# Eight-core state-space block: idle products on TensorE at the start, operands left in PSUM, the last norm as two VectorE operations, and small projections signalled per block

### What is the reference?

```python
# x: (2, 4096, 256); 8 heads of 64, state of 128
xn = layernorm(x)
z, xBC, dt = split(xn @ W_in, [512, 1280])
dt = softplus(dt + dt_bias)
xBC = silu(causal_conv4(xBC, conv_w, conv_b))
xi, B, C = split(xBC, [512, 640])
y = ssd(xi * dt, -exp(A_log) * dt, B, C) + D * xi      # scan over the sequence
y = y * silu(z)
y = y * rsqrt(mean(y * y) + 1e-5) * rms_w
h = xn + y @ W_out
attn = (h - mean(h)) * rsqrt(var(h) + 1e-5) * ln_g + ln_b
return x + attn + tanh(xn @ W1 @ W2 @ W3 + bias)
```

### What was edited?

Eighteen products of zeros are put into TensorE's list ahead of and between the first steps. `x_times_dt` reads PSUM and not the copy in SBUF; the sum of `y` stays in PSUM and the gate multiplies it from there. The last norm becomes two VectorE operations per block, and the steps on GpSimd and ScalarE that did it go. The addition in the softplus goes from VectorE to GpSimd. The projection of the step sizes signals per block. The lists of all engines are ordered anew around this.

```diff
+            def warm(i):                                   # TensorE
+                pe.wait_ge(blank_made, 1)
+                for _ in range(WARM):                      # WARM = 3
+                    mul(st_bank[:, :], blank[:, 0:P], blank[:, :], start=True, stop=True)
...
+            warm(0)
+            warm(1)
             transpose_x(0, 0)
             transpose_x(0, 1)
-            dt_project(0)
+            warm(2)
+            warm(3)
+            dt_project(0, 0)
+            dt_project(0, 1)
+            warm(4)
+            dt_project(0, 2)
+            warm(5)
             f_inner()
...
+            def softplus_den(k):                           # GpSimd, was VectorE
+                m = blocks_of(k) * H
+                pool.wait_ge(ee_done, k + 1)
+                if k >= 1:
+                    pool.wait_ge(rc_done, k)
+                g.tensor_scalar(den[:, 0:m], ee[:, 0:m], 1.0, 2.0, ALU.mult, ALU.add).then_inc(den_done, 1)
...
-                v.tensor_tensor(heads(xdt[:, b % 2]), heads(xr[:, b % 2]), per_head(dts[:, k % RING, j * H:(j + 1) * H]), ALU.mult)\
+                v.tensor_tensor(heads(xdt[:, b % 2]), heads(tok0[:, :]), per_head(dts[:, k % RING, j * H:(j + 1) * H]), ALU.mult)\
                     .then_inc(xdt_done, 1)
...
-                v.tensor_tensor(yg[:, b % 2, 0:DI], yd_bank[:, :], t1[:, b % 2], ALU.add).then_inc(ya_done, 1)
+                v.tensor_tensor(yd_bank[:, :], yd_bank[:, :], t1[:, b % 2], ALU.add).then_inc(ya_done, 1)
...
-                v.tensor_tensor(yg[:, b % 2, 0:DI], yg[:, b % 2, 0:DI], gate[:, b], ALU.mult).then_inc(yg_done, 1)
+                v.tensor_tensor(yg[:, b % 2, 0:DI], yd_bank[:, :], gate[:, b], ALU.mult).then_inc(yg_done, 1)
...
-                take(tok0, xr_done, b + 1)                 # own_x_tokens
+                take(tok0, xdt_done, b + 1)
...
-                take(yd_bank, ya_done, b + 1)              # y_diag
+                take(yd_bank, yg_done, b + 1)
...
-                g.tensor_tensor(shift2[:, b:b + 1], mv2[:, b, 0:1], minus_one[:, 0:1], ALU.mult).then_inc(rs2_done, 1)
-            def last_shift(b):                             # GpSimd
-            def last_gain(b):                              # GpSimd
-            def output(b):                                 # GpSimd
-            def last_apply(b):                             # ScalarE
-            def final_gain():                              # VectorE, last block
-            def final_output():                            # VectorE, last block
...
+            def last_gain(b):                              # VectorE
+                if b == 0:
+                    dve.wait_ge(l_ln, 32)
+                dve.wait_ge(mv2_done, b + 1)
+                v.scalar_tensor_tensor(out=hh[:, b % 2], in0=hh[:, b % 2], scalar=mv2[:, b, 0:1], in1=lng[:, :],
+                                       op0=ALU.subtract, op1=ALU.mult).then_inc(hg_done, 1)
+
+            def output(b):                                 # VectorE
+                dve.wait_ge(hg_done, b + 1)
+                dve.wait_ge(rs2_done, b + 1)
+                dve.wait_ge(res_done, b + 1)
+                if b >= 2:
+                    dve.wait_ge(stored[b % 2], 16 * (b // 2))
+                v.scalar_tensor_tensor(out=obuf[:, b % 2], in0=hh[:, b % 2], scalar=rs2[:, b:b + 1], in1=ft[:, b],
+                                       op0=ALU.mult, op1=ALU.add).then_inc(out_done, 1)
...
+            branch_project(6)                              # TensorE, end of its list
             out_project(6)
             transpose_y(7)
-            branch_project(6)
+            branch_project(7)
             out_project(7)
-            branch_project(7)
```

More of the change, by code:

```diff
@@ L670, in _ @@
             valid_dt(0)
+            combine(0)
+            run_on(0, 2)
+            norm_scale(4)
+            run_on(0, 1)
+            run_on(0, 0)
             dt_sum(1)
-            norm_scale(4)
+            dt_biased(1)
+            halo(1)
             norm_shift(4)
[L674 to L677, removed]
             norm_variance(5)
             norm_scale(5)
+            weights_end(0)
+            softplus_den(1)
+            dt_relu(1)
             series_start(1)
@@ L720, in _ @@
             decay_exponents(2)
+            norm_variance(7)
+            combine(1)
+            run_on(1, 2)
+            run_on(1, 1)
+            halo(3)
+            norm_scale(7)
+            run_on(1, 0)
+            weights_end(1)
             valid_dt(2)
-            weights_end(1)
+            combine(2)
             weigh_front(1, 0)
-            combine(2)
             run_on(2, 2)
[L726 to L730, removed]
             dt_sum(3)
@@ L746, in _ @@
             decay_exponents(3)
+            weights_end(2)
+            halo(4)
             norm_variance(8)
-            halo(4)
+            valid_dt(3)
+            norm_scale(8)
+            combine(3)
+            run_on(3, 2)
+            run_on(3, 1)
             weigh_front(2, 0)
             weigh_front(2, 1)
-            valid_dt(3)
             dt_sum(4)
-            norm_scale(8)
-            norm_shift(8)
             dt_biased(4)
+            softplus_den(4)
             dt_relu(4)
@@ L793, in _ @@
             dt_end(5)
+            decay_exponents(5)
+            weigh_front(3, 2)
+            halo(6)
+            combine(4)
+            run_on(4, 2)
+            run_on(4, 1)
+            out_weights()
+            run_on(4, 0)
+            norm_scale(9)
             valid_dt(5)
+            halo(7)
+            norm_shift(9)
             weights_end(4)
[L796 to L803, removed]
+            combine(5)
             dt_sum(6)
             dt_biased(6)
-            norm_shift(9)
-            add_bias(8)
+            weigh_front(4, 0)
+            softplus_den(6)
+            weigh_front(4, 1)
+            weigh_front(4, 2)
             dt_relu(6)
             series_start(6)
-            weigh_front(4, 1)
-            weigh_front(4, 2)
-            combine(5)
             series_square(6)
             series_terms(6)
+            series_join(6, 0)
             run_on(5, 2)
-            series_join(6, 0)
             series_join(6, 1)
+            series_join(6, 2)
+            series_join(6, 3)
+            halo(8)
+            series_join(6, 4)
+            dt_end(6)
+            decay_exponents(6)
+            z_low()
             run_on(5, 1)
             run_on(5, 0)
[L820 to L823, removed]
+            norm_variance(10)
+            c_low()
             weights_end(5)
-            decay_exponents(6)
-            z_low()
-            c_low()
+            weigh_front(5, 0)
             valid_dt(6)
-            weigh_front(5, 0)
-            combine(6)
             dt_sum(7)
             dt_biased(7)
-            weigh_front(5, 1)
-            add_bias(9)
+            combine(6)
+            run_on(6, 2)
+            softplus_den(7)
             dt_relu(7)
             series_start(7)
-            run_on(6, 2)
             series_square(7)
@@ L940, in _ @@
-            add_skip(3)
             weigh_x(3)
             add_input(1)
-            last_gain(1)
             decay_state(3)
-            output(1)
+            add_bias(10)
+            add_skip(3)
+            last_variance(1)
+            series_join(10, 4)
+            dt_end(10)
+            skip_x(4)
+            last_scale(1)
+            last_variance(2)
+            decay_exponents(10)
             weigh_x(4)
+            rms_scale(3)
+            last_scale(2)
+            add_skip(4)
@@ L962, in _ @@
-            skip_x(5)
+            add_skip(5)
+            weigh_x(6)
+            last_variance(3)
+            decay_state(6)
             add_input(3)
-            output(2)
-            add_skip(5)
-            decay_state(6)
-            last_variance(3)
+            skip_x(6)
+            last_scale(3)
+            add_skip(6)
+            add_input(4)
             last_variance(4)
-            last_scale(3)
             last_scale(4)
-            weigh_x(6)
-            skip_x(6)
-            last_shift(3)
@@ L1485, in _ @@
             new_state(2)
+            x_times_dt(3)
             weigh(3, 1)
+            output(0)
+            scale_off(3)
             y_low(2)
-            tap(10, 5, 0)
-            tap(10, 5, 1)
-            scale_off(3)
-            x_times_dt(3)
-            tap(10, 5, 2)
+            tap(10, 0, 0)
             weigh(4, 0)
+            tap(10, 0, 1)
             last_h(2)
+            last_stats(1)
+            tap(10, 1, 0)
             last_stats(2)
-            sum_y(3)
-            tap(10, 0, 0)
-            tap(10, 0, 1)
+            new_state(3)
+            weigh(4, 1)
             tap(10, 0, 2)
-            apply_gate(3)
-            weigh(4, 1)
-            new_state(3)
-            x_times_dt(4)
+            last_sums(1)
             last_sums(2)
-            weigh(5, 0)
-            y_low(3)
-            scale_off(4)
-            low_rows(10)
```

(175 more changed lines are left out.)

734 lines of the change are left out of this document (330 added, 404 removed).

### What did one profiled run look like?

How to read it: one execution, slowest core, us unless ns; L and a number is a source line. 1 busy time by engine, 2 the same in 40 slices (tenths; PEclk the granted TensorE clock), 3 DMA queues, 4 the chain that set the end, 5 groups by cost and what they waited for, 6 DMA issues and landing times. The chain is left out here.

```text
span 243.2 us, 4449 instructions; the slowest of 8 cores (240.8 to 243.2 us)
## 1 busy us (share of the span) xinstructions
PE 214.6 (88%) x1244; PEld 177.1 (73%) x1252; DVE 192.1 (79%) x399; ACT 181.5 (75%) x345; POOL 181.6 (75%) x437
## 2 busy tenths in 40 slices
PE   0278987899999989959999999999999999999990
PEld 0166966878788768947979777678797887778770
DVE  2265979999999999997995857996778698778663
ACT  2556879999999998957878998569485857877341
POOL 6262534588683788988577586988398999999994
PEclk9999979999999999979999999999999999999997
DMA  5988322202010000000000000000000000000011
GB/s 112 238 289 163 72 67 66 65 0 67 0 44 4 1 0 0 3 0 1 3 1 0 0 3 0 0 4 1 0 1 3 22 24 0 0 23 3 22 44 43
DMA packets 8619, 8.46 MB, mean 35 GB/s; under 512 B 658, under 2 KB 8340, under 8 KB 8596
## 3 DMA queue, kind: packets, MB, share of 16 engines
q1 hardware_dynamic: 8452, 8.14, 12.6%
q10 hardware_dynamic: 144, 0.05, 0.1%
HBM read 7.14 MB, written 1.05 MB: 34 GB/s over the span
## 5 line engine op out<-in xcount | busy, mean ns | idle before, releaser
L1058 DVE SCALAR_TENSOR_TENSOR u<-conv,smalls,u 128x384 f32<-128x384 f32 (+1 forms) x174 | 102.8, 598 | 12.9 <-ACT u L1655 9.5
L2034 PE MATMUL conv<-xhl,wh 128*128 128x388 f32 (+1 forms) x232 | 65.6, 366 | 6.4 <-DVE u L1058 6.3
L2034 PEld LDWEIGHTS conv<-xhl,wh 128*128 128x128 f32 x232 | 40.5, 195 | 17.8 <-issue 17.1
L1655 ACT ACTIVATE u<-conv,smalls 128x384 f32<-128x384 f32 (+1 forms) x58 | 38.2, 658 | 13.5 <-PE conv L2034 13.2
L2034 PE MATMUL conv<-xhl,wl 128*128 128x388 f32 (+1 forms) x116 | 39.5, 340 | 0.0
L526 POOL TENSOR_TENSOR xw<-xr,wts 128x512 f32<-128x512 f32 x24 | 25.2, 1061 | 3.3 <-ACT xr L1676 2.3
L1668 ACT ACTIVATE xs<-u 128x768 f32<-128x768 f32 (+3 forms) x36 | 24.7, 697 | 0.3 <-issue 0.2
L2117 PE MATMUL st_bank<-xw,bt 128*128 128x512 f32 x48 | 24.6, 609 | 0.0
L1602 ACT ACTIVATE xn<-xin,shift,rs 128x256 f32<-128x256 f32 x32 | 16.9, 595 | 8.4 <-POOL shift L380 8.4
L2034 PEld LDWEIGHTS conv<-xhl,wl 128*128 128x128 f32 x116 | 22.5, 194 | 0.0
L2034 PE MATMUL zf_bank<-wh,xhl 128*128 128x512 f32 (+1 forms) x64 | 19.7, 359 | 0.0
(11 more groups left out here) (194 smaller groups left out, 590.6 us busy)
## 6 DMA issues: line engine op xcount, KB each, us to landing
xin<-in_x_dram SPq DMA_DIRECT2D x9, 384.0 KB, 4.5
out_dram<-obuf SPq DMA_DIRECT2D x8, 128.0 KB, 1.7
lay<-in_w_in_dram SPq DMA_DIRECT2D x2, 256.0 KB, 5.1
lay<-in_w_in_dram SPq DMA_DIRECT2D x1, 512.0 KB, 6.7
mm<-in_w_out_dram SPq DMA_DIRECT2D x1, 512.0 KB, 6.6
xin<-in_x_dram SPq DMA_DIRECT2D x3, 128.0 KB, 2.4
lay<-in_f1t_dram SPq DMA_DIRECT2D x1, 256.0 KB, 7.7
lay<-in_f2t_dram SPq DMA_DIRECT2D x1, 256.0 KB, 7.9
```

The lines of the kernel that those rows point to most:

```text
L1058: v.scalar_tensor_tensor(out=u[:, ct, 0:w], in0=conv_bank(k, ct)[:, at:at + w], scalar=cw[:, ct, t:t + 1], in1=u[:, ct, 0:w], op0=ALU.mult ...
L1655: s.activation(u[:, ct, 0:w], conv_bank(k, ct)[:, LEAD:LEAD + w], ACT.Identity, bias=cb[:, ct:ct + 1], scale=cw[:, ct, HALO:TAPS]).then_in ...
L2034: last = mul(to, a, c, start=i == 0, stop=i == len(pairs) - 1)
```

### How long did it take before?

| what | before |
|---|---|
| time, median of 3 | 246.53 us |
| profiled execution, its time / its span | 245.81 us / 243.2 us |
| TensorE busy | 214.6 us (88%) |
| VectorE busy | 192.1 us (79%) |
| ScalarE busy | 181.5 us (75%) |
| GpSimd busy | 181.6 us (75%) |
| granted TensorE clock, slowest core | 0.980 |
| VectorE `yg<-yg,lay`, both in SBUF, mean | 812 ns |
| VectorE `yg<-yd_bank,t`, one in PSUM, mean | 679 ns |
| GpSimd last gain / last sum, mean | 811 / 800 ns |

### What happened to the run time?

The kernel takes 238.49 us after the change (median of 4 runs, 237.58 to 238.82) and 246.37 us before it (4 runs).

The account below looks back on a forecast made before the run. The prediction took TensorE to bound the kernel after its first third. It summed 246.5 - 2.0 (tail) - 0.5 (TensorE's idle time) - 1.5 (start) - 0.5 (order and PSUM) = 242.0 us, range 239.5 to 245.0.

Parts of the forecast that it names:

- the four terms of the forecast: Savings counted: 2.0 us in the tail, 0.5 us of TensorE's idle time, 1.5 us at kernel begin, 0.5 us for order and PSUM.
- the end of the kernel: Tail after the last mean and variance: gain on VectorE beside the power, then one operation, ending at 239.1 us, 2.0 us less.
- the start: TensorE's first small products and transposes: idle products before and between speed them up, an earlier first convolution carries through, 1.5 us less.
- The own blocks: Late stretch, read from 211 to 229 us: TensorE's work stays the same, only its idle time is saved, about 0.5 us.
- rest term: Whole kernel: the new order and the multiplies from PSUM give perhaps 0.5 us more.
- its way to be slower: Eight blocks: VectorE releases tok0 and yd_bank late, holding TensorE 0.6 us more each, 4.8 us, 246.9 us; slower 0.06.
- VectorE can take them: From 211 to 229 us: VectorE has 3.2 us free, enough for two new operations per block of about 0.5 us each.

### Why the forecast had the sign and missed the size

The main cause of the 7.9 us is the new order of the engines' lists, and with it the operands left in PSUM, not the parts for which 4.5 us were forecast. The same operations in the old lists gave 0.7 us (ratio 0.9970); in the new lists they give 7.9 us (0.9673). That run had four list entries moved, TensorE's last six steps as in the new lists and the norm at places that I chose, and it left out the zeros, the moved softplus addition and the signals per block. The zeros are worth nothing that was measured, so about 7 us hang on the rest of the order and the two small parts. On one core these 7 us lie from the 35th convolution projection to the diagonal product of the last own block: 120.36 us with the old lists, 113.32 us with the new. In the new lists, operands put back in SBUF cost 4.3 us.

How the 7 us divide is open. The moved softplus addition and the signals per block were not tried alone, and the first is no mere detail: in the kernel before, this addition was held on VectorE for 1.37, 1.20 and 1.11 us in place of 0.18 us, and after the change it no longer runs there.

Of the four terms of the forecast only the end of the kernel came near, with 1.6 of 2.0 us. That the sign was right is in part luck: the start, for which 1.5 us of gain were counted, took 1.5 us longer on that core, and larger terms that were not in the sum made up for it.

- **A gap was overlooked.** The forecast took TensorE as bound from 120 us on, VectorE as nearly full ahead of that, and counted nothing between. But from 90 to 120 us TensorE was busy for only 26.29 of 30 us, at a granted clock of 0.94. Three small VectorE operations were held for 1.06 to 1.37 us each by long GpSimd operations at the same time, TensorE waited 2.73 us for the tap behind them, and its next products took 0.53 us in place of 0.34 us. In the kernel after, the stretch between the same two projections is 5.2 us shorter on one core. With only two list entries moved in the kernel before (a long bias addition of GpSimd later, two small table products of VectorE earlier), it was 4.1 us shorter and the kernel 2.6 us faster. This is the largest difference of any stretch, and its term was missing. The 2.6 us are not part of the 7 us above, as the run that gave 0.7 us had these two moves.

- **The own blocks: 0.5 us counted, 3.9 us found.** The forecast said that only TensorE's idle time there, 0.5 us, could be saved. Over the whole stretch from the 35th projection to the last diagonal product, 117.24 us became 113.32 us on one core. The step that failed is that 18 us near the end stood for the whole, and that a TensorE shown as busy, whose ends are modelled, was taken as one at full pace: from 120 to 184 us it was busy for 62.77 us before and for 64.00 us after, but ran 363 products before and 383 after.

- **PSUM operands: part of 0.5 us counted, 4.3 us measured in the new lists.** With SBUF operands put back in the kernel after, its ratio went from 0.9673 to 0.9847. The forecast left these multiplies in a rest term, and my later estimate from VectorE's own rows (0.13 us, 16 times) was half the size. On six of the eight cores the stretch of the own blocks was then 2.7 us longer; on the other two, one of them the slowest, it was 4.3 us longer, as TensorE waited 0.98 us for GpSimd and its granted clock was then 0.83 for 10 us. So one part that was missing is mutual: untouched operations slowed as well, VectorE's gain from 524 to 640 ns and GpSimd's skip product from 1048 to 1157 ns. In the old lists the operands alone made the kernel 5.6 us slower, because TensorE waited 3.93 us for `tok0`, the bank with a block's x by tokens, which VectorE now released later; with two of VectorE's entries moved they made it 1.8 us faster. So the mechanism that the forecast named as its way to be slower, banks released late, is real, and the new lists are one way to avoid it. Its size came near, 5.6 us against 4.8 us, but not in the form that was forecast: it was one wait of 3.93 us and one of 1.47 us and a lower clock behind the first, not 0.6 us in each of eight blocks. (Those 4.8 us on top of 242.0 us are also 246.8 us, not 246.9.) The Trainium skill, page "SBUF — State Buffer", section "Who interferes with whom", states that a VectorE instruction with two SBUF inputs contends with a GpSimd instruction that reads SBUF, and one with at most one SBUF input does not, outside the modes that use both port pairs. By that rule the trace agrees: 887 ns with two SBUF inputs, 679 ns with one.

- **The norm: right in the chain, wrong in "VectorE can take them".** The last chain shrank by 1.6 us (3.40 to 1.84 us), where 2.0 us were forecast. The missing 0.4 us are the variance and power on GpSimd: they took 0.45 and 0.68 us beside VectorE's last operations, where the forecast had them at their old 0.19 and 0.55 us. But idle time of VectorE is not room in its list: the norm alone in the old lists made the kernel 3.1 us slower, with 10.3 us of new work on VectorE and 4.2 us of waiting on it. Only with the new lists is it carried without a gap on TensorE. The old norm put back into the new lists, at places that I chose, took some 14 us more than the new one; how much of that is the places is open.

- **The start: -1.5 us forecast, nothing or a small loss.** The forecast was that products of zeros ahead of the first real ones would bring TensorE's faster pace sooner; they did not. The small products behind them still start 0.21 us apart, against 0.11 us later, although the profile gives the granted clock of that stretch as 1.00; this is the pace of the lower of the two levels, 1.2 GHz. Without the zeros the ratio was 0.9659 against 0.9673 with them, the same within the intervals. When the fast pace comes differs by core: on core 0 at 21.45 us with the zeros and at 19.55 us without them, on core 2 at about 19.8 us with them and after 20.2 us without. On core 2 the first projection starts as early as in the kernel before (23.92 and 23.94 us), and the 25th 1.5 us later. The step that failed is that an engine kept busy earlier would be fast earlier.

### What carries over to other kernels?

When a change re-orders lists that all engines follow, read the stretch where the bounding engine idles most, however far from the changed operations, and look there for small operations that take many times their usual length. A part that helps in one order can cost in another: a bank held one step longer cost 5.6 us until two entries were moved, and idle time of an engine did not mean that its list could take two more operations. Where VectorE and GpSimd were both busy, leaving one operand in PSUM sped up both, so it was worth more than the time saved on the operation itself. And compare all cores: here the slowest one lost 1.6 us more than six others, after a wait that all had.

### What did the runs show that was not expected?

- VectorE operations on 4 and 6 columns took 1.06 and 1.09 us beside a long GpSimd operation, and 0.22 and 0.25 us in the kernel after, where they run at another time.
- After TensorE had waited 3.93 us for a bank, most of the small products behind the wait started 0.21 us apart, not 0.11 us, and the first diagonal product came 6.9 us later than in the kernel before (24.3 against 17.4 us after the 46th projection in both).
- On the slowest core of the kernel after, TensorE worked with hardly a break from 9.91 us on, and its four products of 256 columns from 19.20 us still took 1.91 us, where four like them took 1.03 us at 27.58 us.
